# Four graph layers on one core: 64x64 attention products moved onto quarters of the array

## The edit

- The queries lose their padding: a scores tile is 48 matmuls of 64 x 64 operands (before 24 of 128 x 128 by 64). Row half r of the array is one head, column half b is one graph, and row halves write different banks.
- Attention on values goes onto quarters too, 48 matmuls of 64 x 64 by 64 for each tile (before 24). For this, the value projection puts head halves on different partitions: a tile is 48 matmuls with 64 stationary columns and 256 moving ones (before 12 with 128 and 512). The heads of the Q and K weights are reordered when they are loaded.
- The layer-1 relation is computed only within each graph: 96 matmuls of 64 stationary columns by 64 on column halves (before 48 of 128 by 128). Masking, square and split into halves work on 64 columns in place of 128.
- The two bank_z banks are one pair: two tiles' scores, or outputs, fill both, and are released together. The query split of ScalarE and VectorE is one 128-partition operation in place of two of 64. The softmax weights have a buffer for each tile, and one transpose for each.
- The calls in all engine bodies are put in another order (not shown).

```diff
-        q_hi, q_lo = (sb(f"q_{s}", [P, NJ, NT * B2, P], F16) for s in ("hi", "lo"))
+
+        q_hi, q_lo = (sb(f"q_{s}", [P, NC, ROWS], F16) for s in ("hi", "lo"))
...
-        rel_sq = h_b[:, 0, :].rearrange("p (t n) -> p t n", t=NT)
+        prow = sb("prow", [P, NT, 2, NJ, 2, N], F16)
+        pt = sb("pt", [P, NT, 2, NJ, P], F16)
...
-        bank_z = [bank(f"bank_z{i}") for i in range(2)]
+
+        z_pair = ctx.enter_context(nc.psum_tensor("bank_z", [P, 2 * D], F32))
...
                 dst = b_bank(g, J_REL)
                 pe.wait_ge(b_lo, NB * g + J_M1 + NC)
-                n = 0
                 for t in range(NT):
-                    s = slice(t * P, (t + 1) * P)
+                    n = 0
                     for c in range(NC):
                         for k, q in ((ht_hi(g), qb_hi), (ht_hi(g), qb_lo), (ht_lo(g), qb_hi)):
-                            mm = pe.matmul(dst[:, s], k[:, c, s], q[:, c, s], start=(n == 0),
-                                           stop=(n == 3 * NC * NT - 1), skip_group_check=True)
+                            for b in range(B2):
+                                s = slice(t * P + b * N, t * P + (b + 1) * N)
+                                mm = pe.matmul(dst[b * N:(b + 1) * N, t * N:(t + 1) * N], k[:, c, s], q[:, c, s],
+                                               start=(t == 0 and n == 0), stop=(n == 3 * NC - 1), skip_group_check=True)
                             n += 1
...
+            def z_free(g, j):
+
+                if counts(NZR * g + ZR_BEFORE[j]):
+                    pe.wait_ge(z_read, NZR * g + ZR_BEFORE[j])
 
...
                 weights_here(f"V{L}", g, t)
-                rows_product(p_bank(g, J_V[L] + t), f"V{L}", halves(g), t).then_inc(p_done, 1)
+                dst = p_bank(g, J_V[L] + t)
+                n = 0
+                for c in range(NC):
+                    for a, w in ((ht_hi(g), w_hi), (ht_hi(g), w_lo), (ht_lo(g), w_hi)):
+                        for b in range(B2):
+                            rows = slice(t * P + b * N, t * P + (b + 1) * N)
+                            for r in range(2):
+                                heads = slice(r * NJ * HD, (r + 1) * NJ * HD)
+                                mm = pe.matmul(dst[r * HD:(r + 1) * HD, b * NJ * HD:(b + 1) * NJ * HD],
+                                               a[:, c, rows], w[f"V{L}"][:, c, heads],
+                                               start=(n == 0 and b == 0), stop=(n == 3 * NC - 1), skip_group_check=True)
+                        n += 1
...
 
-                bank_s = z_bank(g, Z_S[L] + t)
+                if t % 2 == 0:
+                    z_free(g, Z_S[L] + t // 2)
                 if t == 0:
                     pe.wait_ge(p_lo, NPJ * g + J_K[L] + NC)
                 for j in range(NJ):
-                    for b in range(B2):
-                        dst = bank_s[:, (j * B2 + b) * N:(j * B2 + b + 1) * N]
-                        keys = slice(t * P + b * N, t * P + (b + 1) * N)
-                        for n, (q, k) in enumerate(((q_hi, k_hi), (q_hi, k_lo), (q_lo, k_hi))):
-                            mm = pe.matmul(dst, q[:, j, t * B2 + b, :], k[:, j, keys],
-                                           start=(j == 0 and b == 0 and n == 0), stop=(n == 2), skip_group_check=True)
-                mm.then_inc(z_done, 1)
+                    for n, (q, k) in enumerate(((q_hi, k_hi), (q_hi, k_lo), (q_lo, k_hi))):
+                        for r in range(2):
+                            for b in range(B2):
+                                rows = slice(t * P + b * N, t * P + (b + 1) * N)
+                                mm = pe.matmul(bank_z[r][half(b), (2 * j + t % 2) * N:(2 * j + t % 2 + 1) * N],
+                                               q[half(r), j, rows], k[half(r), j, rows],
+                                               start=(t % 2 == 0 and j == 0 and n == 0), stop=(n == 2),
+                                               skip_group_check=True)
+                if t % 2:
+                    mm.then_inc(z_done, 1)
 
             def attend(L, g, t):
-                dst = z_bank(g, Z_A[L] + t)
+                if t % 2 == 0:
+                    z_free(g, Z_A[L] + t // 2)
                 pe.wait_ge(pt_in[t], weights_in(L, g))
                 pe.wait_ge(p_lo, NPJ * g + J_V[L] + t + 1)
-                for h in range(H):
-                    j, r = h // 2, h % 2
-                    v = [v_nat[:, t, s, h * HD:(h + 1) * HD] for s in range(2)]
-                    if L == 2:
-                        p = [pt_pairs[t % 2][:, s, j, :, r, :] for s in range(2)]
-                    else:
-                        p = [pt[:, t % 2, r, s, j, :] for s in range(2)]
-                    for n, (sv, sp_) in enumerate(((0, 0), (0, 1), (1, 0))):
-                        if L == 2:
-                            mm = pe.matmul(dst[r * HD:(r + 1) * HD, j * P:(j + 1) * P], v[sv], p[sp_],
-                                           start=(j == 0 and n == 0), stop=(n == 2), skip_group_check=True)
-                        else:
-                            mm = pe.matmul(dst[:, h * HD:(h + 1) * HD], p[sp_], v[sv],
-                                           start=(h == 0 and n == 0), stop=(n == 2), skip_group_check=True)
-                mm.then_inc(z_done, 1)
+                if L == 2:
+                    for jj in range(2):
+                        for b in range(B2):
+                            for n, (sv, sp_) in enumerate(((0, 0), (0, 1), (1, 0))):
+                                for r in range(2):
+                                    for i in range(2):
+                                        j = 2 * jj + i
+                                        c = 2 * P * jj + P * (t % 2) + b * N
+                                        mm = pe.matmul(bank_z[r][half(i), c:c + N],
+                                                       v_nat[half(r), t, sv, (b * NJ + j) * HD:(b * NJ + j + 1) * HD],
+                                                       pt[half(r), t, sp_, j, half(b)],
+                                                       start=(t % 2 == 0 and jj == 0 and b == 0 and n == 0),
+                                                       stop=(n == 2), skip_group_check=True)
+                else:
+                    for j in range(NJ):
+                        for n, (sv, sp_) in enumerate(((0, 0), (0, 1), (1, 0))):
+                            for r in range(2):
+                                for b in range(B2):
+                                    mm = pe.matmul(bank_z[r][half(b), (2 * j + t % 2) * HD:(2 * j + t % 2 + 1) * HD],
+                                                   pt[half(r), t, sp_, j, half(b)],
+                                                   v_nat[half(r), t, sv, (b * NJ + j) * HD:(b * NJ + j + 1) * HD],
+                                                   start=(t % 2 == 0 and j == 0 and n == 0),
+                                                   stop=(n == 2), skip_group_check=True)
+                if t % 2:
+                    mm.then_inc(z_done, 1)
...
                 j = J_Q[L] + c
                 act.wait_ge(p_done, NPJ * g + j + 1)
-                if g == 0 and c == 0:
-                    if L == 2:
-                        act.wait_ge(blocks_zero, 1)
-                    else:
+                if L == 3:
+                    if g == 0 and c == 0:
                         act.wait_ge(setup_v, 11)
-                for r in range(2):
-                    f = slice(r * HD, (r + 1) * HD)
-                    dst = q_hi[f, c, :, r * N:(r + 1) * N]
-                    src = p_slot(g, j)[f, :].rearrange("p (g q) -> p g q", q=N)
-                    if L == 3:
-                        cp = act.activation(dst, src, ACT.Identity, bias=bias_q[f, c:c + 1])
-                    else:
-                        cp = act.activation(dst, src, ACT.Copy)
-                cp.then_inc(p_hi, 1)
+                    act.activation(q_hi[:, c, :], p_slot(g, j)[:, :], ACT.Identity, bias=bias_q[:, c:c + 1])\
+                       .then_inc(p_hi, 1)
+                else:
+                    act.activation(q_hi[:, c, :], p_slot(g, j)[:, :], ACT.Copy).then_inc(p_hi, 1)
...
-            def attn2_hi(g, t):
-                act.wait_ge(z_done, NZ * g + Z_A[2] + t + 1)
...
+            def attn2_hi(g, u):
+                act.wait_ge(z_done, NZ * g + Z_A[2] + u + 1)
+                act.activation(ht_hi(g)[:, :, 2 * u * P:2 * (u + 1) * P], chunks(z_pair), ACT.Copy, scale=1.0 / PS)\
                    .then_inc(attn_hi, 1)
```

More of the change, by code:

```diff
@@ L95, in gnn_kernel @@
         vb_hi, vb_lo = v_nat[:, :, 0, :], v_nat[:, :, 1, :]
[L99 to L103, removed]
-        rel_sq = h_b[:, 0, :].rearrange("p (t n) -> p t n", t=NT)
+        prow = sb("prow", [P, NT, 2, NJ, 2, N], F16)
+        pt = sb("pt", [P, NT, 2, NJ, P], F16)
+        rel = sb("rel", [P, NT, N], F32)
+        rel_sq = sb("rel_sq", [P, NT, P], F32)
```

(182 more changed lines are left out.)

512 lines of the change are left out of this document (196 added, 316 removed).

## The computation

```python
h = relu(layernorm(x)); x = x + norm_adj @ (h @ W0) + b0                       # layer 0
h = relu(layernorm(x)); q, k, v = h @ Wq.T, h @ Wk.T, h @ Wv.T                 # layer 1
rel = adj.T * (q @ k.T); rel = rel / norm(rel, axis=2); x = x + rel @ v
h = relu(layernorm(x)); q, k, v = split_heads(h @ w_qkv)                       # layer 2
attn = softmax(where(adj == 0, -inf, q @ k.T * 64 ** -0.5)) @ v
o = attn @ w_proj + b_proj; x = x + o + layernorm(o) * gamma + beta
h = relu(layernorm(x)); q, k, v = h @ Wq + bq, h @ Wk + bk, h @ Wv + bv        # layer 3
x = x + softmax(q @ k.T / 8 + where(adj == 0, -1e9, 0)) @ v
```

## The kernel as it stood

| | |
|---|---|
| time, median of 3 runs | 2136.64 us (2135.67 to 2138.71) |
| profiled execution: its time / its span | 2138.55 us / 2136.8 us |
| TensorE busy | 2040.4 us, 95% of the span, 15473 matmuls |
| VectorE busy | 1550.1 us, 73% |
| ScalarE busy | 969.8 us, 45% |
| GpSimd busy | 1146.0 us, 54% |
| chain that ended last | 91% on TensorE, 4% on VectorE |
| granted TensorE clock, mean | 0.986 |

### One profiled run, no edit

One profiled execution on the slowest core, in us unless ns is written; L12 is line 12 of the kernel. 1 busy time (PEld: TensorE's weight loads), 2 busy tenths in 40 slices (PEclk: granted clock), 3 DMA queues, 4 the chain that ended last, 5 costly groups with the idle time before them and its releaser, 6 DMA issues.

```text
span 2136.8 us, 39697 instructions
## 1 busy us (share of the span) xinstructions
PE 2040.4 (95%) x15473; PEld 1080.0 (51%) x15473; DVE 1550.1 (73%) x2699; ACT 969.8 (45%) x1521; POOL 1146.0 (54%) x1565
## 2 busy tenths in 40 slices
PE   6799999999999999999999999999999999999967
PEld 3445555555455545545554555545545554554434
DVE  5686777877677786776877677787767778676665
ACT  3545444454434535444453444535443453544422
POOL 5364655646455564645656455564645656464452
PEclk9899999999999999999999999999999999999988
DMA  5533444344245433434444234533424453243333
GB/s 158 163 60 58 75 78 84 70 75 89 55 75 84 86 70 62 87 75 75 75 81 83 55 73 78 88 70 73 92 55 75 80 90 70 60 86 59 70 65 60
DMA packets 497403, 166.48 MB, mean 78 GB/s; under 512 B 474560, under 2 KB 474560, under 8 KB 497216
## 3 DMA queue, kind: packets, MB, share of 16 engines
q1 hardware_dynamic: 497216, 163.94, 40.3%
HBM read 29.66 MB, written 16.78 MB: 22 GB/s over the span
## 4 chain that ended last, share of the span: by engine, by line
PE 91%; DVE 4%; issue 1%; DMA 1%; POOL 1%; ACT 1%; SPq 0%; POOLq 0%; DVEq 0%; ACTq 0%
PE bank_p L370 53%; PE bank_b L370 25%; PE bank_z L520 4%; PE bank_b L417 3%; PE bank_z L540 2%; PE bank_b L458 2%; PE bank_z L537 1%; DMA pt<-prow 1%; PE bank_b L467 1%; DVE bn L992 1%; DMA ht<-h 1%; DVE work L1140 0%; DVE ht L1010 0%; DVE adj_sc L946 0%; PE bank_z L391 0%
## 5 line engine op out<-in xcount | busy, mean ns | idle before, releaser
L1433 POOL TENSOR_SCALAR var_eps<-mean_var 128x1 f32<-128x1 f32 x320 | 97.9, 306 | 427.4 <-DVE mean_var L997 416.5
L370 PE MATMUL bank_p<-ht,Q_hi 128*128 128x512 f16 x1024 | 307.3, 382 | 17.2 <-DMA ht<-h 17.2
L370 PE MATMUL bank_p<-V_hi,ht 128*128 128x512 f16 x1024 | 317.8, 379 | 0.0
L370 PE MATMUL bank_p<-ht,K_hi 128*128 128x512 f16 x1024 | 304.6, 379 | 0.0
L1436 POOL TENSOR_TENSOR rstd<-var_eps,neg_half 128x1 f32<-128x1 f32 x320 | 192.8, 603 | 26.7
L370 PE MATMUL bank_p<-ht,Q_lo 128*128 128x512 f16 x512 | 195.3, 381 | 0.0
L370 PE MATMUL bank_p<-ht,K_lo 128*128 128x512 f16 x512 | 194.0, 379 | 0.0
L370 PE MATMUL bank_p<-V_lo,ht 128*128 128x512 f16 x512 | 194.0, 379 | 0.0
L1451 POOL TENSOR_TENSOR work<-work,row_max 128x512 f32<-128x512 f32 x128 | 132.4, 1044 | 100.2 <-DVE row_max L1112 100.2
L776 ACT ACTIVATE work<-work 128x512 f32<-128x512 f32 x128 | 80.3, 627 | 222.4 <-POOL work L1451 222.4
L1458 POOL TENSOR_TENSOR work<-work,row_inv 128x512 f32<-128x512 f32 x128 | 133.9, 1046 | 74.5 <-DVE row_inv L1123 73.9
(11 more groups left out here) (148 smaller groups left out, 4875.6 us busy)
## 6 DMA issues: line engine op xcount, KB each, us to landing
x_in<-in_x_dram SPq DMA_DIRECT2D x64, 256.0 KB, 2.8
out_dram<-x_late SPq DMA_DIRECT2D x64, 256.0 KB, 2.3
ht<-h SPq DMA_TRANSPOSE x192, 3.2
pt<-prow SPq DMA_TRANSPOSE x192, 4.5
x_mid<-in_L_gnn_weight_dram SPq DMA_DIRECT2D x1, 1024.0 KB, 5.8
x_late<-in_L_gnn_Wq_dram SPq DMA_DIRECT2D x1, 1024.0 KB, 10.9
work<-in_L_gnn_Wk_dram SPq DMA_DIRECT2D x1, 1024.0 KB, 10.2
x_mid<-in_L_gnn_Wv_dram SPq DMA_DIRECT2D x1, 1024.0 KB, 5.3
```

Source lines behind the costliest of these rows:

```text
L370: mm = pe.matmul(dst, lhs[a], rhs[b], start=(n == 0), stop=(n == 3 * len(pairs) - 1))
L1433: pool.tensor_scalar(var_eps[:, L, t:t + 1], mean_var[:, L, t, 1:2], LN_EPS, None, ALU.add)\
```

## Expected

TensorE was taken to bound the kernel; 2.3 us saved in scores and attends, 1.15 us in the relation and 0.8 us lost in values net 2.6 us for each of 16 groups, 42 us, giving 2095 us, range 2040 to 2200.

## On the chip

The kernel now needs 3.2% less time.

The kernel after the change takes 2066.88 us (median; 2065.46 to 2070.13), against 2136.15 us for the kernel before. The ratio is 0.9677, with a 95% interval of 0.966 to 0.9693: 69 us, or 3.2%, faster. The profiled execution took 2070.13 us, with a span of 2068.3 us; before it was 2138.55 and 2136.8 us.

The account below looks back on a forecast made before the run.

Parts of the forecast that it names:

- That TensorE bounds the kernel: Whole kernel: TensorE is busy for 95% of the span and carries 91% of the chain of waits.
- quarters of the array overlap: Scores and attends: 768 quarter matmuls a group at 10 ns, 7.7 us plus some 2 us for tiling, 2.3 us saved.
- The strongest way to the slower side: Quarter matmuls: weight load or issue sets the pace, 29 ns each, near 2350 us; slower in all had chance 0.37.
- Sum of the products: TensorE, each group: 2.3 us saved in scores and attends, 1.15 in the relation, 0.8 lost in values; net 2.6 us.
- waits by the new order and the paired banks I take as even: Waits between engines: the new call order and paired banks were taken to neither gain nor lose time.
- the one with 15 ns for a quarter matmul: Scores and attends: a slower pace of 15 ns for each quarter matmul, about 2150 us; no chance of its own.

## Looking back

### Why the prediction was right, and what it left out

- **That TensorE bounds the kernel: right.** It was busy for 95% of the span before and 96% after, and every product that was made dearer or cheaper by itself moved the time the same way: the value projections alone put back to full matmuls gave 2054.79 us, the relation alone put back 2076.32 us, where the change has 2066.88 us.
- **The main cause: quarters of the array overlap.** While one 64 x 64 matmul is at work on its quarter of the array, others are at work on the other three. The forecast put a 64 x 64 matmul at 10 ns when four quarters take turns; with the way out it is 9.5 ns in the scores (3.66 us over 384) and about 11 ns in the attends, where a full 128 x 128 one took 29 ns. With the same matmuls ordered so that twelve in a row use one quarter, the kernel took 2259.3 us, 192 us more, and a score matmul 25.5 ns. Full products move 512 columns in 0.216 us, which makes 27 ns for 64 columns (an estimate from these rows): one quarter at a time runs at that pace, and 9.5 ns can't be had without overlap. So the smaller operands without padding give nothing here by themselves: one quarter at a time, twice as many matmuls at 25.5 ns lose to the padded ones at 29 ns. The strongest way to the slower side, that the load or the issue of each matmul sets the pace, is refuted for the order that was used. The Trainium skill says in "TensorEngine Tiling (Array Packing)", section "Tiling Modes", that different tiles of the array can load weights and multiply in parallel. The trace agrees, by 25.5 ns against 9.5 ns.
- **Sum of the products: right in size, in part by luck.** Forecast were 2.3 us saved in scores and attends, with the changes from one tiling of the array (whole, in halves, in quarters) to another counted in, 1.15 us in the relation and 0.8 us lost in the values, 2.6 us for each of 16 groups or 42 us. In the traces scores and attends give 3.87 us, of which 0.78 us goes back in the other products, for the most part in the gaps of 0.09 us ahead of each change of the tiling. The relation gives 1.04 us and the values cost 0.94 us. That is 3.2 us for a group. With all of these products put back into their old form and all else left as changed, the kernel took 2109.76 us: the products are worth 43 us by the medians, 37 us by the two spans. The 3.2 us for a group would make 51 us. A part went into waits, for the most part for the transposes of the softmax weights: marked idle was 0.64 us in that kernel and is 1.12 us with the cheap products, 8 us for 16 groups. So the forecast's sum was 9 us too low, mainly because it had the quarters too dear by 0.8 us for a group, and it left out 8 us of waits that the cheaper products bring back. The two errors cancel, and that 42 us stands so near 43 us is luck.
- **The step that was wrong: "waits by the new order and the paired banks I take as even".** What the change does beside the products was worth 27 us, the distance from 2137.06 us before to 2109.76 us with the old products in the new kernel. This term made the outcome 69 us and not 42 us. It shows in three places (together somewhat over 27 us, as the spans of the two profiled executions lie 31 us apart). In the middle of the run TensorE's idle fell from 1.68 to 0.64 us for a group, some 16 us. From the last relation to the end of the span the kernel before took 182.5 us and the one with the old products 176.3 us, 6 us less; what this comes from was not tried. At the start, TensorE's first layer-0 product began at 12.1 us instead of 18.1 us. The old kernel cleared three buffers of 4096 columns for the padding on GpSimd, to 15.13 us, while VectorE prepared the adjacency: its scaling of the adjacency took 6.88 us, against 1.37 us after. With clears of that length put back into the changed kernel it took 2077.62 us, 8 us more by the ratios (0.9715 against 0.9677). There it was GpSimd's own queue that held TensorE up: its first work on a variance stood behind the clears and began at 16.82 us, against 9.78 us. The forecast named the padding only in TensorE's work, and nothing of what it takes to write the zeros.
- **What stays open.** Which part of the rest shortened the waits in the middle and at the end is not settled. With the new order of the calls, the number of softmax-weight buffers makes no difference: with two instead of four the kernel took 2070.52 us, a ratio of 0.9683 against 0.9677. In the old order this was not tried. The new order of the calls, the paired banks with one release for two tiles, one transpose for a layer-3 tile instead of two, and 94 us less work on VectorE remain, and were not tried apart. So the cause is shown for the products and for the start, and open for the rest of the 27 us.
- **The time**: 2066.88 us lies in the range of 2040 to 2200 us, and 28 us below the likeliest value of 2095 us. Of the forecast's ways to the slower side, the one with 15 ns for a quarter matmul was put at about 2150 us; by its own terms it adds up to 2155 us with relation and values as forecast, or 2174 us with the loss in the values and no gain in the relation. Nothing rests on it.

### What to carry to other kernels

In this kernel small matmuls paid on quarters only when neighbours in the program took turns through the quarters, so the order of the inner loops was worth more than the size of the operands: with the loops over the row and column halves innermost a scores matmul took 9.5 ns, with them outermost 25.5 ns. A padded operand also has a price in clearing it, which can sit at the very start where nothing hides it. When a product gets cheaper, expect the waits behind it to take a part back (here 0.48 us for a group). Look for a product that is forced into a new layout by the others; here the value tiles pay 12 us for the attends, and gaps of 0.09 us come with each change of the tiling, so visits with the same tiling belong together.

### What the runs showed of the hardware

- Four quarters that take turns are 2.7 times as fast as one at a time (9.5 ns against 25.5 ns for 64 columns, each with its weight load), not four times. The full products move 64 columns in 27 ns (an estimate from 0.216 us for 512), so one quarter at a time is at the pace of its columns. On two column halves, the relation's matmuls of 64 columns take 17.1 ns each (1.64 us over 96) where the full ones of 128 columns took 56 ns.
- Value matmuls of 256 columns on column halves take 0.219 us for four of them, on the mean, against 0.217 us for a full one of 512 columns, although their weight loads are twice as many columns in sum and 110 ns each from start to end against 98 ns for full ones. The Trainium skill, "TensorEngine Tiling (Array Packing)", section "Restrictions and Gotchas", says that column tiling and the fast weight load exclude each other. The trace fits it, with 110 ns for 64 stationary columns against 98 ns for 128, and shows that the longer loads are hidden here.
- A change of the tiling costs 0.09 us on the way in (0.31 us from start to start in place of 0.22 us) and about as much on the way out: from the last quarter matmul to the next full product 0.127 us pass, 0.10 us more than the 27 ns of its own columns. The Trainium skill says in "TensorEngine Tiling (Array Packing)", section "Tiling Modes", that a change of the tiling mode drains TensorE. The trace agrees, with 0.09 us.
- A VectorE operation can be held up until a long GpSimd clear ends: a float32 mask of 64 columns took 3.00 us beside a clear and 0.18 us without one, and ended 0.05 us after the clear. The scaling of the adjacency took 6.88 us, and ended 0.08 us after the second of two clears. It is not so for all of VectorE's work: BATCH_NORM_STATS2 took 0.66 us beside such a clear.
